# An LSTM-like recurrence of 2048 steps: common signals for three waits, and o scaled by two instructions

## The diff under test

Three semaphores become parts of common ones. ACT's tanh waits once on `cell_ready`, which g and h*c both raise, where it waited on `g_ready` and `hc_ready`. DVE's reducing instruction waits once on `parts_ready`, which tanh and both scalings of o raise, where it waited on `tanh_ready` and `o_scaled`. DVE scales o by two one-column instructions with a constant each, where one instruction multiplied two columns by a small table. DVE's update of c waits on `i_ready` and `cell_ready`, where it waited on `hc_ready`.

```diff
-                    nc.scalar.activation(bank(6 + t % 2)[:, 0:1], ..., ACT.Tanh, scale=1.0 / SCALE_G).then_inc(g_ready, 1)
+                    nc.scalar.activation(bank(6 + t % 2)[:, 0:1], ..., ACT.Tanh, scale=1.0 / SCALE_G).then_inc(cell_ready, 1)
...
-                    act.wait_ge(g_ready, t + 1)
-                    act.wait_ge(hc_ready, t + 1)
+                    act.wait_ge(cell_ready, 2 * t + 2)
                     nc.scalar.activation(TZ[:, t % 2, 0:5:2], bank(6 + t % 2)[:, 0:1].to_broadcast([P, 3]), ACT.Tanh,
-                                         bias=hc[:, q], scale=sig_i[:, q]).then_inc(tanh_ready, 1)
+                                         bias=hc[:, q], scale=sig_i[:, q]).then_inc(parts_ready, 1)
...
                 dve.wait_ge(o_ready, t + 1)
-                v.tensor_tensor(oz[:, 0:3:2], oz[:, 4:5].to_broadcast([P, 2]), factors, ALU.mult).then_inc(o_scaled, 1)
-
-                dve.wait_ge(tanh_ready, t + 1)
-                dve.wait_ge(o_scaled, t + 1)
+                v.tensor_scalar(oz[:, 0:1], oz[:, 4:5], SCALE_H, None, ALU.mult).then_inc(parts_ready, 1)
+                v.tensor_scalar(oz[:, 2:3], oz[:, 4:5], -1.0, None, ALU.mult).then_inc(parts_ready, 1)
+
+                dve.wait_ge(parts_ready, 3 * t + 3)
...
-                dve.wait_ge(hc_ready, t + 1)
+                dve.wait_ge(i_ready, t + 1)
+                dve.wait_ge(cell_ready, 2 * t + 2)
                 v.scalar_tensor_tensor(c_[:, q], bank(6 + t % 2)[:, 0:1], sig_i[:, q], hc[:, q],
                                        ALU.mult, ALU.add).then_inc(state_ready, 1)
                 dve.wait_ge(state_ready, 2 * t + 2)
-                v.tensor_tensor(hc[:, r], h, c_[:, q], ALU.mult).then_inc(hc_ready, 1)
+                v.tensor_tensor(hc[:, r], h, c_[:, q], ALU.mult).then_inc(cell_ready, 1)
```

More of the change, by code:

```diff
@@ L145, in build_program @@
         h_low = region(SMALL + 6, 1).bitcast(FP16)
-        factors = region(SMALL + 8, 2)
         h_high = region(SMALL + 14, 6).bitcast(FP16).rearrange("p (q s) -> p q s", q=2)
@@ L201, in build_program @@
         i_summed, g_summed, o_summed = sem("i_summed"), sem("g_summed"), sem("o_summed")
-        i_ready, g_ready, o_ready, tanh_ready = sem("i_ready"), sem("g_ready"), sem("o_ready"), sem("tanh_ready")
-        o_scaled, h_ready = sem("o_scaled"), sem("h_ready")
-        state_ready, hc_ready = sem("state_ready"), sem("hc_ready")
+        i_ready, o_ready, parts_ready = sem("i_ready"), sem("o_ready"), sem("parts_ready")
+        h_ready = sem("h_ready")
+        state_ready, cell_ready = sem("state_ready"), sem("cell_ready")
         out_transposed, result_ready, stored = sem("out_transposed"), sem("result_ready"), sem("stored")
@@ L639, in _ @@
                     act.wait_ge(g_summed, t + 1)
-                    nc.scalar.activation(bank(6 + t % 2)[:, 0:1], bank(NGATE * k + 1)[:, col:col + 1], ACT.Tanh, scale=1.0 / SCALE_G).then_inc(g_ready, 1)
+                    nc.scalar.activation(bank(6 + t % 2)[:, 0:1], bank(NGATE * k + 1)[:, col:col + 1], ACT.Tanh, scale=1.0 / SCALE_G).then_inc(cell_ready, 1)
                     act.wait_ge(o_summed, t + 1)
@@ L935, in _ @@
             layernorm(range(NT - TPC, NT))
-            for part, value in ((TZ[:, :, 1:4:2], ROUND_H), (OZ[:, :, 1:2], -1.0), (OZ[:, :, 3:4], 1.0),
-                                (factors[:, 0:1], SCALE_H), (factors[:, 1:2], -1.0), (h_high[:, 0, 0:1], 0.0)):
+            for part, value in ((TZ[:, :, 1:2], ROUND_H), (TZ[:, :, 3:4], ROUND_H), (OZ[:, :, 1:2], -1.0), (OZ[:, :, 3:4], 1.0),
+                                (h_high[:, 0, 0:1], 0.0), (h_high[:, 1, 0:1], 0.0)):
                 chain.step(v.memset(part, value))
-            v.memset(hc[:, 0:1], 0.0).then_inc(hc_ready, 1)
+            v.memset(hc[:, 0:1], 0.0).then_inc(cell_ready, 1)
             v.memset(h_low[:, 0:1], 0.0).then_inc(h_ready, 1)
```

## What the kernel has to compute

```python
def step(carry, xs):
    h, c = carry
    xi_t, xf_t, xg_t, xo_t = xs
    i_t = jax.nn.sigmoid(xi_t + h @ V_i)
    g_t = jnp.tanh(xg_t + h @ V_c)
    o_t = jax.nn.sigmoid(xo_t + h @ V_o)
    c_new = h * c + i_t * g_t
    h_new = o_t * jnp.tanh(c_new)
    return ((h_new, c_new), h_new)
(_, _), hs = lax.scan(step, (h0, c0), (xi, xf, xg, xo))
```

## Where the time went without the edit

| what | value |
|---|---|
| median of 3 runs | 2832.86 us |
| lowest and highest run | 2827.75 and 2836.7 us |
| profiled execution, its own time | 2829.23 us |
| profiled execution, span | 2827.5 us |
| PE busy | 2346.5 us (83%) |
| DVE busy | 1742.7 us (62%), 13013 instructions |
| ACT busy | 1453.3 us (51%), 8454 instructions |
| chain that ended last | ACT 42%, PE 30%, DVE 17%, issue 9% |
| mean granted clock of TensorE | 0.99 |

### Profiler output for the unedited kernel

One profiled execution on the slowest core, in us unless ns is written; L12 is line 12 of the kernel. 1 busy time (PEld: TensorE's weight loads), 2 busy tenths in 40 slices (PEclk: granted clock), 3 DMA queues, 4 the chain that ended last, 5 costly groups with the idle time before them and its releaser, 6 DMA issues.

```text
span 2827.5 us, 80370 instructions
## 1 busy us (share of the span) xinstructions
PE 2346.5 (83%) x27014; PEld 1363.8 (48%) x27014; DVE 1742.7 (62%) x13013; ACT 1453.3 (51%) x8454; POOL 31.5 (1%) x34
## 2 busy tenths in 40 slices
PE   4989878888888888888888888888888888888887
PEld 4764466444444444444444444444444444444444
DVE  6457787666666666666666666566666666666665
ACT  5431135555555555555555555555555555555554
POOL 0000021000000000000000000000000000000000
PEclk9999989999999999999999999999999999999999
DMA  7010000000000000000000000000000000000000
GB/s 262 2 38 0 0 1 7 2 2 2 2 2 2 2 2 2 2 2 2 2 2 2 2 2 2 2 2 2 2 2 2 2 2 2 2 2 2 2 2 17
DMA packets 12882, 27.68 MB, mean 10 GB/s; under 512 B 1971, under 2 KB 9654, under 8 KB 10422
## 3 DMA queue, kind: packets, MB, share of 16 engines
q1 hardware_dynamic: 10406, 22.02, 2.2%
q10 hardware_dynamic: 2064, 0.55, 0.1%
HBM read 21.52 MB, written 1.05 MB: 8 GB/s over the span
## 4 chain that ended last, share of the span: by engine, by line
ACT 42%; PE 30%; DVE 17%; issue 9%; DMA 1%; SPq 0%; DVEq 0%; ACTq 0%
ACT work L647 25%; DVE work L951 13%; ACT work L638 12%; PE psum L458 12%; ACT psum L640 5%; PE psum L384 4%; PE psum L482 3%; PE psum L328 3%; PE psum L480 2%; PE psum L440 2%; PE psum L341 2%; DVE work L872 1%; DVE FT L910 1%; DMA work<-in_adj_dram 1%; PE psum L448 1%
## 5 line engine op out<-in xcount | busy, mean ns | idle before, releaser
L440 PE MATMUL psum<-MASKT,identity_b 128*128 128x448 bf16 x6076 | 1477.5, 350 | 0.0
L480 PEld LDWEIGHTS psum<-work,MASK 128*128 128x128 f16 x6144 | 504.2, 95 | 883.8 <-issue 871.0
L638 ACT ACTIVATE work<-psum 128x1 f32<-128x1 f32 x2048 | 351.3, 172 | 1065.3 <-PE psum L482 1065.3
L647 ACT ACTIVATE work<-psum,work 128x3 f32<-128x3 f32 x2048 | 727.0, 355 | 9.2 <-DVE work L959 6.4
L946 DVE TENSOR_TENSOR work<-work 128x2 f32<-128x2 f32 x2048 | 329.7, 161 | 535.7 <-ACT work L642 535.4
L458 PE MATMUL psum<-work,MASK 128*128 128x1 f16 x2048 | 334.2, 163 | 387.4 <-DVE work L951 385.1
L480 PE MATMUL psum<-work,MASK 128*128 128x1 f16 x6144 | 642.3, 163 | 0.0
L482 PE MATMUL psum<-work,MASK 128*128 128x1 f16 x6144 | 642.1, 163 | 0.0
L951 DVE CUSTOM_DVE_ANT_0 work<-work 128x5 f16<-128x5 f32 x2048 | 344.1, 168 | 312.5 <-ACT work L647 29.0
L440 PEld LDWEIGHTS psum<-MASKT,identity_b 128*128 128x128 bf16 x6076 | 436.0, 96 | 183.7
L482 PEld LDWEIGHTS psum<-work,MASK 128*128 128x128 f16 x6144 | 504.0, 96 | 0.0
(11 more groups left out here) (139 smaller groups left out, 1262.5 us busy)
## 6 DMA issues: line engine op xcount, KB each, us to landing
work<-in_adj_dram SPq DMA_DIRECT2D x16, 1024.0 KB, 5.1
work<-in_L_ffn_Wd_dram SPq DMA_DIRECT2D x4, 512.0 KB, 5.9
out_dram<-work SPq DMA_DIRECT2D x4, 256.0 KB, 2.3
work<-in_L_ffn_bd_dram SPq DMA_DIRECT2D x1, 512.0 KB, 6.3
W<-in_L_ffn_W_dram ACTq DMA_DIRECT2D x1, 256.0 KB, 2.9
watt<-in_L_gnn_w_att_dram ACTq DMA_DIRECT2D x2, 64.0 KB, 5.9
work<-in_L_gnn_Wq_dram SPq DMA_DIRECT2D x1, 64.0 KB, 8.0
Wfc<-in_L_gnn_W_fc_dram ACTq DMA_DIRECT2D x1, 64.0 KB, 5.7
```

Of the source, the lines that this page charges most:

```text
L440: nc.tensor.matmul(bank(b)[:, HALF:CH], identity_b[:], MASKT[:, part % NGATE, 0:CH - HALF], start=False, stop=False, skip_group_check=True)
L480: nc.tensor.matmul(into, Vparts[:, gate, 0, :], h_high[:, q, 0:1], start=False, stop=False, skip_group_check=True)
L638: nc.scalar.activation(sig_i[:, q], bank(NGATE * k)[:, col:col + 1], ACT.Sigmoid, scale=1.0 / SCALE_G).then_inc(i_ready, 1)
L647: nc.scalar.activation(TZ[:, t % 2, 0:5:2], bank(6 + t % 2)[:, 0:1].to_broadcast([P, 3]), ACT.Tanh, bias=hc[:, q], scale=sig_i[:, q]).then ...
```

## Expected

The prediction took the latency of a step's ring over PE, ACT and DVE as the bound. Two waits at 3 ns each gave 6 ns a step, about 12 us in all, hence 2821 us, range 2792 to 2838 us.

## On the chip

The edit saved 1.1% of the run time.

The changed kernel takes 2800.82 us (median of 4 runs, 2795.57 to 2804.78), the kernel before 2834.14 us (4 runs, 2827.75 to 2836.7). The ratio is 0.9885 with a 95% interval of 0.9867 to 0.9902: 33 us less, where 12 were forecast.

What follows compares the result with a forecast made beforehand.

Steps and rivals of the forecast that it cites:

- Latency of a step binds: Whole recurrence: a step's latency, from PE's matmuls over ACT's gates and tanh to DVE's reduction and back, sets the time.
- two of three: Waits removed on ACT and DVE: three go, and two of them were said to lie on the ring.
- Each of the two waits on the ring is worth 0 to 10 ns, 3 likeliest: Extra waits before ACT's tanh and DVE's reduction: 0 to 0.01 us each, 3 ns likeliest; 6 ns a step together.
- one nanosecond saved in each of 2048 steps: Scaling from one step to the whole recurrence: 1 ns saved per step makes 2 us.
- One wait and two look alike: DVE's reduction, two waits, starts 0.04 us after tanh; L946, one wait, 0.04 us after o; rows resolve only 0.01 us.
- The second scaling hides beside tanh: DVE's added scaling of o: ends near 2000.81, frees the reduction by about 2000.85, before 2000.88, so beside the ring.
- The added wait before c's update hides: DVE before c: may push h*c's end some 0.04 us to 2000.35, but the tanh reading it starts at 2000.49.
- the way to a slower kernel that the prediction named: DVE's two scalings take 0.04 us more, reduction waits 0.01 us each step: 2853 us; slower by over 0.3%: chance 0.12.

## Review

### Why the prediction was right or wrong

The direction was right and the range (2792 to 2838 us) held the 2800.82 us; the size was not: 12 us were forecast and 33 came. The range held it by its width, since only 9 of the 33 us come from what the sum counted. In what follows, the ring is the chain of one step, from TensorE's matmuls over ScalarE's gates and tanh to VectorE's reducing instruction and back.

**Main cause.** The kernel before had a wait of its own in VectorE's stream in front of the reducing instruction, on the scaling of o. The common signal took it away. With that alone, one scaling kept and ScalarE untouched, the kernel took 2808.66 us against 2834.82, about four fifths of the gain (27.7 of 31.4 us in the recurrence). It had cost in two ways. In each normal step the reduction could not start before 105 ns after that wait, 5 ns later than tanh's end allowed: 1137.7 against 1133.3 ns, 9 us in 2048 steps. And the sequencer, which reads VectorE's instructions in, had not read ahead past it. So where one of VectorE's borders of 128 instructions, the unit in which its code is fetched, came behind the wait, an instruction was up to 369 ns late. Of the 2048 steps 80 were 224 to 369 ns longer than their neighbours, 22.4 us in all, and 64 of these long steps came from this wait. The other 16, 3.7 us, came from the wait of its own that ScalarE had in front of tanh, on h*c.

**"Latency of a step binds": right.** TensorE, ScalarE and VectorE each wait for the next in every step, and VectorE's 104 us of extra busy time cost nothing. (Two waits go, both on the ring, not "two of three": c's update waited for h*c before and waits for the common signal of g and h*c now. Four semaphores, not three, become two common ones.)

**"Each of the two waits on the ring is worth 0 to 10 ns, 3 likeliest": right in the bounds for a normal step, wrong in how it was split.** The wait on ScalarE was worth 0.3 ns in a normal step (1137.7 to 1137.4 ns), as g's own end holds tanh. With that wait alone gone the kernel took 2828.68 us against 2830.17, and 16 of the 80 long steps were gone. The wait on VectorE was worth 4.4 ns in a normal step, more than forecast. Together the normal steps gave 9 us of the 12 forecast.

**The step that failed** was "one nanosecond saved in each of 2048 steps", that is, one normal step read and multiplied. The sum had no term for the 80 long steps, 22.4 us and two thirds of the gain. They stood in the view of waits of the kernel before: 16 times "issue" in front of each of four instructions, 32 waits of tanh for h*c, and 80 waits of the reduction for tanh, in 2048 steps that should all be alike.

**"One wait and two look alike": a wrong reading of right rows.** The reduction started 0.04 us after tanh's end, and so did the scaling after o's end. But the reduction was released 105 ns after the wait on the scaling, which happened to lie 5 ns behind tanh. The rows of busy instructions leave such waits out; the records of the waits show them. Of the wait on ScalarE the same reading was right: g's end held tanh.

**"The second scaling hides beside tanh": right, but only together with the common signal.** In the changed kernel it ends 86 ns before the reduction starts. With the two scalings put into the kernel before and its waits kept, the kernel took 2924.73 us, 95 us more than that kernel's 2830.17, since the wait of its own came 51 ns later and the reduction 105 ns behind it. That is the way to a slower kernel that the prediction named, with some five times the cost that it put on it.

**"The added wait before c's update hides": right in a normal step.** In both kernels c starts 71 to 72 ns behind h (medians). But with two waits in front of c, VectorE has a wait of its own there, and a border right behind it does cost, as the next paragraph shows.

**What the second scaling brings.** With the changed kernel put back to one scaling the time was 2805.48 us; in its trace 16 long steps added 2.2 us, which the times alone do not resolve. The eight instructions a step keep the border of 128 always at the same instruction. That is worth 2 us where it falls well, and costs 17 us where it falls badly: with two memsets ahead of the recurrence, which put the border in front of c, right behind the only wait of its own that is left (on `cell_ready`), the kernel took 2819.39 us. With six memsets, which put it in front of the reduction, it took 2802.34 us.

The Trainium skill, Advanced Engine Details and Errata, section Sequencer Loop, says that engine instructions are pushed into a queue, where they wait for semaphores, and that other engine instructions can be read and queued while a control instruction executes. The runs agree with the first as far as a wait rides on an engine instruction: with no wait of its own left on VectorE, each code packet started 1.7 to 2.9 us before the instruction behind its border. If a wait of its own counts as a control instruction, the runs do not bear out the second.

Left open: that the sequencer does not read ahead past such a wait is inferred from where borders cost and from when the code packets start, as the trace has no record of the reading itself. What the delay at a border consists of is not shown: the border's own packet starts 0.6 us or more after the late instruction, so that instruction did not wait for this packet. ScalarE's border was placed by its one late instruction, not counted from the start of its code; its packets, in steps 6, 32, 58, 83, 109 and 134, fit that place.

### What to carry to other kernels

In a loop bound by latency, look for waits that are instructions of their own: two waits in front of one instruction are one too many, even if the extra one seems long fulfilled, and a semaphore that both producers raise makes them one. Do not take one step for all: compare steps, and take counts like 16 in 2048 as a period (here 128 instructions of code). If such a wait must stay, choose the number of instructions a step, or a few ahead of the loop, so that the border never falls between it and the next instruction that has time to spare, and look again after every edit, as two memsets moved the time by 17 us.

### What was not expected of the hardware

- On VectorE, in the kernel before, the instruction behind a wait of its own on a late signal started 105 or 106 ns after that wait's record in 1968 of 2048 steps. In the changed kernel, where one wait rides on it, it started 23 ns after the signal (median).
- VectorE and ScalarE fetched code in packets of 8192 bytes, 128 instructions. Right behind a wait of its own, a border made tanh 228 to 243 ns late, c 273 to 292 ns, and the reduction 350 to 369 ns. As the second to fourth instruction behind it, the accumulator read, h and c were still 309 to 361 ns late. With no wait of its own left on VectorE, none of its 95 borders showed a cost.
- In the changed kernel all normal steps take 1133.3 ns, and the gap from tanh's start to the reduction's is 386 to 387 ns (5th to 95th percentile); before it was 391 to 394.
